# Second-layer steps of chunks 5 to 13 placed one to a block in a two-layer graph attention kernel on 8 cores

**Trace summary.** The page is one execution under the profiler, slowest core; times in us unless marked ns, Lnnn a source line. Parts: engine busy times, 40 slices in busy tenths (PEclk is TensorE's granted clock), DMA queues, the critical chain, the costliest instruction groups (busy, mean ns, idle before and its releaser), DMA issues.

```text
span 893.5 us, 24265 instructions; the slowest of 8 cores (884.0 to 893.5 us)
## 1 busy us (share of the span) xinstructions
PE 728.3 (82%) x10782; PEld 677.8 (76%) x10782; DVE 701.3 (78%) x1277; ACT 179.7 (20%) x394; POOL 232.7 (26%) x127
## 2 busy tenths in 40 slices
PE   7987978898887788688788879788887878888893
PEld 2676878798887778687778868787877877777873
DVE  0499859798796888878788796878788687868967
ACT  3678970101010101001020200101020010102025
POOL 0000004333233150604215060521507061330600
PEclk9999999999999999999999999999999999999897
DMA  9979999999999999999999999999999999999900
GB/s 270 341 228 307 339 343 336 325 337 331 338 332 329 337 318 344 339 293 343 337 326 332 326 340 333 334 323 330 343 322 343 337 340 335 334 351 317 327 9 24
DMA packets 44376, 279.11 MB, mean 312 GB/s; under 512 B 5232, under 2 KB 6640, under 8 KB 11760
## 3 DMA queue, kind: packets, MB, share of 16 engines
q1 hardware_dynamic: 43552, 277.43, 92.2%
q10 hardware_dynamic: 720, 0.13, 0.1%
HBM read 277.02 MB, written 0.52 MB: 311 GB/s over the span
## 4 chain that ended last, share of the span: by engine, by line
DVE 34%; PE 29%; DMA 26%; issue 6%; POOL 3%; ACT 2%; DVEq 0%; SPq 0%; ACTq 0%
DMA raw<-adj 25%; PE psum L491 18%; DVE masks L984 15%; PE psum L562 7%; DVE late L1129 5%; POOL late L1315 3%; DVE late L1147 2%; DVE late L1098 2%; PE psum L410 2%; DVE rows L989 1%; DMA own<-xT 1%; DVE y L1016 1%; DVE late L1078 1%; DVE stats L996 1%; PE psum L428 1%
## 5 line engine op out<-in xcount | busy, mean ns | idle before, releaser
L491 PE MATMUL psum<-rows,masks 128*128 128x129 f16 (+1 forms) x8192 | 530.4, 223 | 135.9 <-DVE masks L984 124.6
L491 PEld LDWEIGHTS psum<-rows,masks 128*128 128x128 bf16 x8192 | 498.5, 99 | 156.5 <-DVE masks L984 150.2
L984 DVE TENSOR_SCALAR masks<-raw,wg 128x2048 bf16<-128x2048 int32 (+1 forms) x250 | 339.1, 1368 | 72.0 <-DMA raw<-adj 61.7
L1315 POOL TENSOR_TENSOR late<-own,late 128x512 bf16<-128x512 fp8e4 x112 | 217.5, 1958 | 574.4 <-DVE late L1129 574.4
L562 PE MATMUL psum<-late 128*128 128x129 f16 x1792 | 122.9, 224 | 8.6 <-POOL late L1315 8.6
L562 PEld LDWEIGHTS psum<-late 128*128 128x128 bf16 x1792 | 111.7, 100 | 9.7 <-POOL late L1315 9.6
L1129 DVE SCALAR_TENSOR_TENSOR late<-es_bc,neg_ed,own 128x512 bf16<-128x512 f32 x112 | 108.0, 975 | 8.9 <-PE psum L562 6.6
L717 ACT ACTIVATE staged<-psum 128x258 f32<-128x258 f32 (+1 forms) x30 | 11.4, 385 | 451.9 <-PE psum L491 451.9
L1147 DVE SCALAR_TENSOR_TENSOR late<-late,factors,psum 128x387 f32<-128x387 f32 (+1 forms) x112 | 46.4, 476 | 46.7 <-PE psum L562 46.6
L705 ACT ACTIVATE own<-masks 128x2048 fp8e4<-128x2048 bf16 x32 | 59.9, 1899 | 5.1 <-DVE masks L984 5.1
L1098 DVE SCALAR_TENSOR_TENSOR late<-h,weights,late 128x128 f16<-128x128 f32 x128 | 36.9, 353 | 0.6
(11 more groups left out here) (139 smaller groups left out, 382.0 us busy)
## 6 DMA issues: line engine op xcount, KB each, us to landing
raw<-adj SPq DMA_DIRECT2D x242, 1024.0 KB, 10.2
late<-adj SPq DMA_DIRECT2D x10, 1024.0 KB, 12.0
own<-xT SPq DMA_DIRECT2D x16, 256.0 KB, 8.6
x_in<-x SPq DMA_DIRECT2D x16, 256.0 KB, 11.0
raw<-adj SPq DMA_DIRECT2D x8, 256.0 KB, 5.7
masks<-adj SPq DMA_DIRECT2D x1, 1024.0 KB, 11.8
rows<-adj SPq DMA_DIRECT2D x1, 1024.0 KB, 14.3
out<-masks SPq DMA_DIRECT2D x1, 256.0 KB, 2.3
```

The source lines that it names most:

```text
L491: last = nc.tensor.matmul(psum[:, sum_bank(c, half), pair * DE:pair * DE + width], mask[:, t * CW + i * P:t * CW + (i + 1) * P], rows[:, b ...
L984: nc.vector.tensor_scalar(masks[:, n % MASKS, part], raw_block(n)[:, part], 0.0, mask_w[:, b:b + 1], ALU.is_gt, ALU.mult).then_inc(masks_r ...
L1315: nc.gpsimd.tensor_tensor(mask1(c, s, 1), own[:, half, c * CT + t], mask1(c, s, 0), ALU.subtract).then_inc(mask_d_ready, 1)
```

**Starting point.**

| | before |
|---|---|
| time, median of 3 runs | 896.17 us (896.16 to 896.42) |
| the profiled execution's own time | 895.32 us |
| its span, slowest of 8 cores | 893.5 us |
| spans of the 8 cores | 884.0 to 893.5 us |
| PE busy | 728.3 us, 82% |
| DVE busy | 701.3 us, 78% |
| POOL busy | 232.7 us, 26% |
| HBM read | 277.02 MB |

**Task.**

```python
# layer 0: scores depend on the source node alone
h = tanh(x @ W0 + b0); inp = x @ W0; e = (h @ a0)[:, 0]
w = where(adj > 0, exp(e - max), 0);  att = w / sum(w)
x = layernorm(x + att @ inp)
# layer 1: scores depend on both nodes
h = x @ W1; e = (h @ a1[:D])[:, None] + (h @ a1[D:])[None, :]
e = where(e > 0, e, 0.01 * e)
x = layernorm(x + elu(softmax(where(adj > 0, e, -1e12)) @ h))
```

**Change tried.** Until now chunks 5 to 14 used the last line of each table, with two steps at one block in several places and the two flushes at 10 and 14. A new line is put before it. Chunks 5 to 13 use the new line: DVE steps at 6, 7, 8, 10, 11, 12, 13 and 15, PE steps at 7, 8, 9, 11, 13, 14, 15 and 16, flushes at 12 and 17. Places 16 and 17 are blocks 0 and 1 of the chunk after. Chunk 14 keeps the old line, chunks 0 to 4 keep theirs. No instruction is added or dropped.

```diff
 STEPS_VEC = ((15, 16, 17, 18, 24, 25, 26, 27), (13, 14, 16, 17, 19, 21, 22, 24), (10, 11, 13, 14, 16, 18, 19, 20),
-             (9, 10, 11, 12, 14, 15, 16, 18), (7, 8, 9, 10, 12, 13, 14, 15), (6, 6, 7, 8, 9, 9, 10, 11))
+             (9, 10, 11, 12, 14, 15, 16, 18), (7, 8, 9, 10, 12, 13, 14, 15), (6, 7, 8, 10, 11, 12, 13, 15), (6, 6, 7, 8, 9, 9, 10, 11))
 STEPS_PE = ((16, 17, 18, 19, 25, 26, 27, 28), (14, 15, 17, 18, 20, 22, 23, 25), (11, 12, 14, 15, 17, 19, 20, 21),
-            (10, 11, 12, 13, 16, 17, 18, 19), (8, 9, 10, 11, 14, 14, 15, 16), (7, 8, 8, 9, 11, 11, 12, 13))
-FLUSH_VEC = (21, 30), (19, 26), (16, 22), (14, 20), (12, 17), (10, 14)
+            (10, 11, 12, 13, 16, 17, 18, 19), (8, 9, 10, 11, 14, 14, 15, 16), (7, 8, 9, 11, 13, 14, 15, 16), (7, 8, 8, 9, 11, 11, 12, 13))
+FLUSH_VEC = (21, 30), (19, 26), (16, 22), (14, 20), (12, 17), (12, 17), (10, 14)
...
         for c in range(max(n // B - 3, 0), min(n // B, C - 1)):
-            at = times[min(c, len(times) - 1)]
+            at = times[-1] if c == C - 2 else times[min(c, len(times) - 2)]
             found += [(c, s) for s in range(len(at)) if n == (c + 1) * B + at[s]]
```

**Outcome.** About level: a run takes 0.33% more time than it did.

The change makes the kernel slower. It took 899.42 us (median of 18 runs, 896.05 to 906.77) against 896.53 us for the kernel before in the same rounds; the ratio is 1.0033, with a 95% interval of 1.002 to 1.0047. The range reaches far up because in some runs one die had a lower clock than the other; the ratio leaves such runs out.

The account below looks back on a forecast made before the run. The matrix stream was taken to set the pace, DMA engines 98% busy at 332 GB/s. Of 9 us idle in nine chunks, 1 to 2 were counted as gain, giving 894.8 us, range 890.5 to 898.0 us.

Parts of the forecast that it names:

- the second flush, moved behind the next chunk's norm: Chunk start, before place 2: the 1.66 us flush joins about 3 us of DVE work; estimated lag 3 us, held by raw slots.
- The rival: Each chunk's start: late flush and norm delay mask 18, starving PE then raw slots; 0.5 us per chunk, about 900.5 us; slower 0.17.
- the old flush wait: DVE waiting for PE at nine flushes, 37.5 us, about 4 us each; claimed to lie mostly off the path.
- spreading the steps: One step to a block keeps DVE within a block of the stream; 1 to 2 us of 9 us counted as gain.
- The change removes nothing: Over the changed chunks: the change only moves steps apart and both flushes later, taking away a local pile-up.

**Why the prediction was wrong.**

It forecast 894.8 us, a small gain; the kernel took 899.42 us. Point by point:

**The step that failed** is the estimate that the second flush, moved behind the next chunk's norm, puts DVE 3 us behind, "which the raw slots should hold", so that it costs nothing. It cost about 0.9 us per chunk. In the sum only DVE's own lag was set against the raw slots, and in the trace the lag does not stay there. Norm and flush together put mask 18 5.83 us behind mask 17 (6.2 us in the mean of all chunk starts, 4.2 before); PE idles 3.79 us, and its granted clock is 0.55 in the next stretch, so that block 18 takes 3.65 us instead of 2.04; the projection of the new rows is late and DVE waits 4.37 us for it; for 6 us no mask is made, no raw slot is given back, and the stream falls from 340 to 303 GB/s with its DMA engines 90% busy. **The place of that flush is the main cause of the measured loss:** with only that flush moved from place 17 to 19, all steps left as changed, the kernel took 891.62 us against 899.81 us for the change on the same chip, 8.2 us less, and 0.67% (0.41 to 0.94%) less than the kernel before. The reverse holds too: the kernel before with only its second flush moved from place 14 to 17 took 2.6% longer, and with that flush at 19 the same time (ratio 1.0002). The trace of one chunk start shows the links of the chain, but not what each is worth.

**The rival came near by luck.** The prediction named this collision as the strongest way to a slower kernel, with a chance of 0.17 for slower by over 0.2%, and priced it at 0.5 us per chunk, which would end at 900.5 us. The kernel took 899.42 us. But the price was about half of the 8.2 us in nine chunks that one flush is worth, and the rival set no gain against it. Two errors of opposite sign gave nearly the right time.

The clock's part fits the Trainium skill, TensorE: Matmul & The Clock Gate, section "HAM oscillation — how this bites in real kernels": a wait between bursts of matmuls lets the gate throttle TensorE, and the next burst starts at half rate. The trace agrees, with 3.65 us for block 18 behind 3.79 us of idle time. Over nine chunk starts on each core the block took more than 2.3 us in none of 72 before and in 28 of 72 with the change; with the flush at 19 it still did in 19, often behind idle times of 1.9 us. How much of the loss the clock carries was not settled. With ten idle matmuls put behind block 17 no block 18 was slow any more, and the ratio was 1.0014, with an interval (0.9991 to 1.0036) that allows all of the loss or next to none of it; nor was the change itself timed on that chip.

**That the old flush wait was mostly off the path** was right. It shrank from 37.5 to 17.9 us in the change without any gain in sum. The clean test is the kernel before with only its second flush moved to 19: DVE's wait ahead of the flushes fell from 36 to 45 us per core to 0.5 us at most, and the time stayed the same, with an interval of 0.3% to either side.

**What spreading the steps is worth** was mis-sized. The prediction gave it 1 to 2 us of the 9 that the DMA engines' idle share left, since the stream, at 332 to 336 GB/s and a share of 0.98 to 0.99, seemed near its own rate. With the flush at 19, the spread steps and the first flush at 12 took 4.9 us less than the kernel before on the same chip (891.62 against 896.47; 6 us by the ratio). The cores moved 336.5 GB/s in the mean, against 333.4 for the change on that chip and 333.5 for the kernel before; two traces of the change gave 331.4 and 333.4, so this difference is not far above what a repeat shows. On the other chip, on which the kernel before took 906.45 us, the ratio was 0.9991 (0.9967 to 1.0015), at most 0.3% of gain. The gain does not come from the flush wait, as the test above shows. "The change removes nothing" misses where DVE's time went: with the steps apart its second-layer masks took 0.81 us each in place of 1.03 (0.83 in the change with the flush at 19, 1.03 in the kernel before with its flush there), and it was busy 24 us less from 355 to 820 us. Whether the gain comes through that was not tested.

On the chip on which both were timed the net is then a gain of 4.9 us from the spread steps less 8.2 us for the place of one flush, which leaves the 3.3 us that the change lost there (899.81 against 896.47). Each of these differences is known to within 2 to 4 us. The forecast had the first term at 1 to 2 us and the second at zero.

**What to carry to other kernels.**

Before moving an instruction to a later slot of an in-order engine, look up what already stands in that slot: here norm and flush, 2.8 and 1.65 us and harmless apart, became a gap that was followed by waits of 4 to 6.5 us on TensorE and VectorE, while the same flush two slots later did no such harm. A lag is to be held against every consumer of that engine, not only against the deepest buffer; here PE ran dry and the projection came late before the stream slowed. And when a change of several numbers comes out slightly negative, it may be a gain and a larger loss: undo the numbers one by one. Here undoing one of them turned a loss of 0.34% into a gain of 0.67%. And a chain read in one chunk is to be counted over all of them before it is believed: the slow block shown here came in 28 of 72.

**What the runs showed of the hardware.**

POOL's masks took 1.10 us each when VectorE ran almost nothing beside them, and 2.7 us each when it ran one mask after the other. Two lines of core 7 after (start, duration, instructions, idle before):

```profile
776.30 10.81 POOL L1315 TENSOR_TENSOR late<-own,late 128x512 bf16<-128x512 fp8e4 x4 [25.91 <-DVE late L1129]
...
791.52 1.10 POOL L1315 TENSOR_TENSOR late<-own,late 128x512 bf16<-128x512 fp8e4 x1 [4.41 <-DVE late L1129]
```

The wait of TensorE's weight load of 4.66 us, up to 784.00, falls into the first of them. It fits the Trainium skill, SBUF — State Buffer, section "SBUF: two separate sides": VectorE and GpSimd share one pair of ports, which one instruction holds as a whole while the other waits, where the VectorE instruction runs in a two-port mode or reads two inputs from SBUF. The trace agrees with one engine holding up the other: VectorE's first-layer masks beside POOL's also took up to 2.12 us in the kernel before, in place of 1.28. That the ports are what they wait for no run here shows.

The share of busy time of the DMA engines says little about a loss of this size: from 355 to 820 us it was 0.98 or 0.99 on every core before and 0.98 to 1.00 after, in both traces of the change, which was 0.3% slower each time. The mean rate does little better: 333.5 GB/s before, 331.4 and 333.4 in the two traces after.
